# Three output groups instead of two in the statistics, convolution and output steps, and shifts of place in the expert rounds

## The edit

The statistics, convolution and output steps now run in `split_step`, which takes the side work at its places (`beside`). Their side work uses PSUM bank 3 alone, as the three-group form occupies banks 0 to 2 and 5 to 7 and the states bank 4. The filler products (`keep_clock`, 512 columns) go. `COPIES` goes from 3 to 2 in all three-group steps, the plain ones too. In the expert rounds the first product moves from place 8 to place 0, where a filler was; and VectorE's loop, which closed its turn after place 10, now closes it inside place 10, after that layer's sums and differences and before the rest of its work.

```diff
-PER_SLOT = (0, 2, 2, 1, 2, 1, 2, 1, 2, 2, 2, 1, 2, 1, 2, 1)
+PER_SLOT = (1, 2, 2, 1, 2, 1, 2, 1, 1, 2, 2, 1, 2, 1, 2, 1)
...
-EDGE = 11
+EDGE = 10
...
-COPIES = 3
+COPIES = 2
...
                 if slot == 0:
-                    mm(PS[6][:, :], CKH[:, 0:128], CKL[:, 0:TILE], start=True, stop=True)
                     at[0] = (g % NE) * MC if isinstance(g, int) else pe.snap((g % NE) * MC)
...
-            def keep_clock():
-                mm(PS[7][:, :], CKH[:, 0:128], CKL[:, 0:TILE], start=True, stop=True)
-
             def statistics(t, slot):
-                if 4 <= slot < 11 or slot == SLOTS - 1:
-                    keep_clock()
                 if slot < 4:
-                    r = mm(PS[5][:, bass.ts(slot, 128)], ONES[:, :], X[:, bass.ds(t * TILE + 128 * slot, 128)],
+                    r = mm(PS[3][:, bass.ts(slot, 128)], ONES[:, :], X[:, bass.ds(t * TILE + 128 * slot, 128)],
                            start=True, stop=True)
...
             def conv(t, slot):
-                if slot < CONV_START:
-                    keep_clock()
                 c = slot - CONV_START
...
-                    r = mm(PS[5][:, 0:NPOS], (CKL if k == 1 else CKH)[:, bass.ts(tap, 128)],
+                    r = mm(PS[3][:, 0:NPOS], (CKL if k == 1 else CKH)[:, bass.ts(tap, 128)],
                            (NPL if k == 2 else NPH)[:, dy:dy + HW, dx:dx + HW], start=(n == 0), stop=(n == 3 * TAPS - 1))
...
-            def split_step(s, opening):
+            def split_step(s, beside=lambda slot: None, r=0, opening=False):
                 for j in range(4):
                     pe.wait_ge(rk_s, 4 * s + j)
                     split_inject(1, IDV, CI[:, 3], True)
+                    beside(8 * r + 2 * j)
                     split_layer(s, j, 0, RH2, RL2, HA, opening and j == 0)
...
+                    beside(8 * r + 2 * j + 1)
                     if j < 3:
                         pe.wait_ge(rk_u, 4 * s + j + 1)
                         split_inject(0, IDU, CI[:, COEF_OF[j]], True)
...
+            with pe.Fori(0, B) as t:
+                for r in range(2):
+                    split_step(S_CONV + 2 * t + r, lambda slot, t=t: conv(t, slot), r)
...
-            def step(s, first, beside=lambda slot: None, r=0, layers=range(8)):
+            def step(s, first, beside=lambda slot: None, r=0, sums=range(8), rest=range(8)):
...
+                        if 2 * j + lay not in rest:
+                            continue
...
+            def opening_part(s, beside):
+                for r in range(2):
+                    step(s + r, False, beside, r, places(0, EDGE + 1, r), places(0, EDGE, r))
+
+            def closing_part(s, beside):
+                step(s + 1, False, beside, 1, places(EDGE + 1, SLOTS, 1), places(EDGE, SLOTS, 1))
...
-            rounds(S_STAT, NT, lambda t, opening: lambda slot: statistics(t, slot))
-            rounds(S_CONV, B, lambda t, opening: lambda slot: conv(t, slot))
...
+            with dve.Fori(0, B) as t:
+                for r in range(2):
+                    split_step(S_CONV + 2 * t + r, lambda slot: conv(t, slot), r)
+            for s in range(S_OUT, S_OUT + 2):
+                split_step(s)
```

More of the change, by code:

```diff
@@ L257, in split_count @@
         def split_count(s, j, lay):
-            return 8 * (s - S_PLAIN) + 2 * j + lay
+            return 8 * (s - S_STAT) + 2 * j + lay
         SIXTEEN_AT = (OFFSET, TILE + 2 * B, TILE + 4 * B, 2 * TILE)
@@ L727, in statistics @@
                         pe.wait_ge(st_sq, t + 1)
-                    r = mm(PS[6][:, bass.ts(q, 128)], ONES[:, :], SQ[:, 0, bass.ts(q, 128)], start=True, stop=True)
+                    r = mm(PS[3][:, bass.ts(q, 128)], ONES[:, :], SQ[:, 0, bass.ts(q, 128)], start=True, stop=True)
                     if q == 3:
@@ L783, in _ @@
             moe_tail(step, expert)
[L784 to L805, removed]
             def split_inject(lay, ident, what, start):
@@ L856, in split_step, with give, statistics_round @@
                     split_layer(s, j, 1, RHU[:, COEF_OF[j]], RLU[:, COEF_OF[j]], HB, False)
-            split_step(S_PLAIN, True)
-            with pe.Fori(S_PLAIN + 1, STEPS) as s:
-                split_step(s, False)
+            def give(i, slot):
+                q = slot - 2
+                if 0 <= q < OGB:
+                    if q == 0:
+                        pe.wait_ge(o_s, i + 1)
+                    r = nc.tensor.transpose(PS[3][:, bass.ts(q, 128)], FIRST_SUM[:, q], ID[:, :])
+                    if q == OGB - 1:
+                        r.then_inc(o_tr, 1)
+                if slot == 7:
+                    pe.wait_ge(o_c, i + 1)
+            def statistics_round(t, opening=False):
+                for r in range(2):
+                    split_step(S_STAT + 2 * t + r, lambda slot: statistics(t, slot), r, opening and r == 0)
+            pe.wait_ge(mo_x, GROUPS)
+            statistics_round(0, True)
+            with pe.Fori(1, NT) as t:
+                statistics_round(t)
+            pe.wait_ge(np_zero, 2)
+            with pe.Fori(0, B) as t:
+                for r in range(2):
+                    split_step(S_CONV + 2 * t + r, lambda slot, t=t: conv(t, slot), r)
+            with pe.Fori(0, OG) as i:
+                split_step(S_OUT + i, lambda slot, i=i: give(i, slot))
+            with pe.Fori(S_PLAIN, STEPS) as s:
+                split_step(s)
             pe.wait_ge(rk_hs, STEPS)
@@ L998, in statistics @@
                     act.wait_ge(st_var, t + 1)
-                    nc.scalar.copy(LV[:, bass.ts(t, TILE)], PS[6][:, :]).then_inc(cn_v, 1)
+                    nc.scalar.copy(LV[:, bass.ts(t, TILE)], PS[3][:, :]).then_inc(cn_v, 1)
             def conv(t, slot):
@@ L1008, in conv @@
                     act.wait_ge(cv_p2, t + 1)
-                    A(TMPC, PS[5][:, 0:NPOS], ACT.Identity, bias=CB[:, :], scale=1.0 / SCALE_C).then_inc(cv_y, 1)
+                    A(TMPC, PS[3][:, 0:NPOS], ACT.Identity, bias=CB[:, :], scale=1.0 / SCALE_C).then_inc(cv_y, 1)
             def step(s, first, beside=lambda slot: None, r=0):
@@ L1053, in split_step @@
                                 A(full, src, ACT.Tanh, scale=1.0 / scale).then_inc(rk_f, 1)
+                            beside(8 * r)
                             continue
@@ L1059, in split_step, with statistics_round, give @@
                             A(SPLIT_FULL[lay][:, sl], SPLIT_SUM[lay][:, sl], ACT.Tanh, scale=1.0 / scale).then_inc(sp_f[g], 1)
-            split_step(S_PLAIN, True)
-            with act.Fori(S_PLAIN + 1, STEPS) as s:
-                split_step(s, False)
+                        beside(8 * r + 2 * j + lay)
+            def statistics_round(t, opening=False):
+                for r in range(2):
+                    split_step(S_STAT + 2 * t + r, lambda slot: statistics(t, slot), r, opening and r == 0)
+            statistics_round(0, True)
+            with act.Fori(1, NT) as t:
+                statistics_round(t)
+            act.wait_ge(cn_v, NT)
+            nc.scalar.preload_act_table_set("natural_log_exp_and_others")
+            A(LV, LV, ACT.Ln, bias=EPS[:, 0:1]).then_inc(cn_v, 1)
+            nc.scalar.preload_act_table_set("exp_and_others")
+            act.wait_ge(cn_v, NT + 1)
+            with act.Fori(0, B) as t:
+                for r in range(2):
+                    split_step(S_CONV + 2 * t + r, lambda slot, t=t: conv(t, slot), r)
+            def give(i, slot):
+                if slot == 6:
+                    act.wait_ge(o_tr, i + 1)
+                    nc.scalar.copy(out_blocks(i, 0), PS[3][:, :]).then_inc(o_c, 1)
+            with act.Fori(0, OG) as i:
+                split_step(S_OUT + i, lambda slot, i=i: give(i, slot))
+            with act.Fori(S_PLAIN, STEPS) as s:
+                split_step(s)
             for i in range(OG):
@@ L1297, in statistics @@
                     tok = bass.ds(t * TILE + 128 * q, 128)
-                    r = TT(DD[:, tok], X[:, tok], PS[5][:, bass.ts(q, 128)], ALU.subtract)
+                    r = TT(DD[:, tok], X[:, tok], PS[3][:, bass.ts(q, 128)], ALU.subtract)
                     if q == 3:
@@ L1324, in state_end @@
                 TT(YB[:, :], PS[4][:, B:2 * B], YB[:, :], ALU.add).then_inc(rk_y, 1)
-            def step(s, first, beside=lambda slot: None, r=0, layers=range(8)):
+            def step(s, first, beside=lambda slot: None, r=0, sums=range(8), rest=range(8)):
                 for j in range(4):
                     for lay, hi in ((0, HA), (1, HB)):
-                        if 2 * j + lay not in layers:
-                            continue
-                        for h in range(2):
+                        for h in range(2) if 2 * j + lay in sums else ():
                             bank = PSUM[:, 2 * lay + h]
@@ L1336, in step @@
                                             AX.X, ALU.add).then_inc(rk_r, 1)
-                        if lay == 0 and j == 0 and not first:
+                        if lay == 0 and j == 0 and not first and 0 in sums:
```

(43 more changed lines are left out.)

## The program it belongs to

```python
x = x + linear_attention(layernorm(x))            # Wq, Wk, Wv, Wr
t = x as 4096 tokens
t = t + experts(layernorm(t))                     # 8 experts, top 2; gelu(t @ W1[e] + b1[e]) @ W2[e] + b2[e]
x = x + conv3x3_grouped(layernorm(x)) + bias      # 9 taps
t = x as (16 images, 256 positions, 128)
def f(z): return tanh(tanh(z @ W1.T + b1) @ W2.T + b2) @ W3.T + b3     # 128 -> 512 -> 512 -> 128
# from position 0 of each image, 255 sequential steps of Runge-Kutta 4:
y = y + dt * (k1 + 2 k2 + 2 k3 + k4) / 6
t = t + all 256 states
```

## Baseline

| | before |
|---|---|
| time, median of 3 | 2909.33 us |
| the profiled execution, its span | 2912.94 us, 2911.1 us |
| granted TensorE clock, mean of the span | 0.98 of full speed |
| busy: TensorE, weight load, VectorE, ScalarE, GpSimd | 97%, 83%, 83%, 52%, 20% |
| chain that ended last: TensorE, VectorE, ScalarE, issue | 92%, 4%, 2%, 2% |
| convolution steps, 1800 to 2130 us: TensorE, VectorE, ScalarE busy | 323.68, 269.50, 133.64 us; clock 1.00 |
| plain steps, 2170 to 2900 us: TensorE, VectorE, ScalarE busy | 726.13, 649.43, 383.81 us; clock 1.00 |

### Profiler output for the unedited kernel

One profiled execution on the slowest core, in us unless ns is written; L12 is line 12 of the kernel. 1 busy time (PEld: TensorE's weight loads), 2 busy tenths in 40 slices (PEclk: granted clock), 3 DMA queues, 4 the chain that ended last, 5 costly groups with the idle time before them and its releaser, 6 DMA issues.

```text
span 2911.1 us, 204519 instructions
## 1 busy us (share of the span) xinstructions
PE 2822.3 (97%) x80498; PEld 2406.9 (83%) x80498; DVE 2408.5 (83%) x13418; ACT 1521.8 (52%) x10124; POOL 585.3 (20%) x903
## 2 busy tenths in 40 slices
PE   7789999999999999999999999999999999999999
PEld 3468888888888888888888887888889999999998
DVE  4668888888888888888888887888888888888888
ACT  5445555555555565555554444444445555555554
POOL 5023323333233233233232000111110000000000
PEclk8779999999999999999999999999999999999999
DMA  3000000000000000000000000000000000000000
GB/s 117 0 8 16 11 11 14 11 12 13 11 14 11 11 14 11 11 14 11 11 14 8 1 0 1 0 0 0 0 17 0 0 0 0 0 0 0 0 0 14
DMA packets 21982, 28.21 MB, mean 10 GB/s; under 512 B 4384, under 2 KB 12896, under 8 KB 21544
## 3 DMA queue, kind: packets, MB, share of 16 engines
q1 hardware_dynamic: 21928, 27.48, 3.1%
HBM read 25.24 MB, written 2.23 MB: 9 GB/s over the span
## 4 chain that ended last, share of the span: by engine, by line
PE 92%; DVE 4%; ACT 2%; issue 2%; DMA 0%; SPq 0%; DVEq 0%; ACTq 0%; POOLq 0%; POOL 0%
PE PSUM L646 22%; PE PSUM L652 20%; PE PSUM L833 14%; PE PSUM L707 12%; PE PSUM L829 6%; PE PSUM L637 5%; PE PSUM L814 3%; PE PSUM L808 2%; DVE PSUM L1334 1%; PE PSUM L744 1%; PE PSUM L673 1%; ACT HA L1017 1%; PE PSUM L677 1%; PE PSUM L714 1%; PE PSUM L484 1%
## 5 line engine op out<-in xcount | busy, mean ns | idle before, releaser
L1334 DVE TENSOR_REDUCE PSUM<-PSUM 128x32 f32<-128x64 f32 x2912 | 624.4, 232 | 98.4 <-PE PSUM L652 52.3
L646 PEld LDWEIGHTS PSUM<-HA,RL 128*128 128x128 f16 x11648 | 396.6, 96 | 205.8 <-ACT HA L1017 194.9
L1018 ACT ACTIVATE PSUM<-PSUM 128x32 f32<-128x32 f32 x2912 | 562.2, 194 | 0.0
L1017 ACT ACTIVATE HA<-PSUM 128x32 f16<-128x32 f32 x1456 | 287.8, 198 | 469.0 <-DVE PSUM L1334 468.9
L1017 ACT ACTIVATE HB<-PSUM 128x32 f16<-128x32 f32 x1456 | 288.0, 199 | 467.4 <-DVE PSUM L1334 467.4
L646 PE MATMUL PSUM<-HA,RL 128*128 128x16 f16 x11648 | 512.1, 170 | 15.4 <-ACT HA L1017 7.6
L646 PE MATMUL PSUM<-HB,RLU 128*128 128x16 f16 x11648 | 511.4, 170 | 4.6 <-ACT HB L1017 0.2
L652 PE MATMUL PSUM<-HA,RH 128*128 128x32 f16 x11648 | 465.2, 177 | 0.0
L652 PE MATMUL PSUM<-HB,RHU 128*128 128x32 f16 x11648 | 464.4, 177 | 0.0
L415 POOL TENSOR_TENSOR G<-G 128x512 f16<-128x512 f32 x256 | 296.3, 1157 | 684.1 <-ACT G L990 684.1
L646 PEld LDWEIGHTS PSUM<-HB,RLU 128*128 128x128 f16 x11648 | 394.0, 96 | 47.9 <-ACT HB L1017 2.4
(11 more groups left out here) (293 smaller groups left out, 6932.0 us busy)
## 6 DMA issues: line engine op xcount, KB each, us to landing
G<-scores SPq DMA_DIRECT2D x64, 256.0 KB, 3.1
N<-in_x SPq DMA_DIRECT2D x8, 256.0 KB, 5.8
NHL<-in_w SPq DMA_DIRECT2D x1, 2048.0 KB, 10.4
STF<-in_w SPq DMA_DIRECT2D x1, 2048.0 KB, 15.1
out<-W2HL SPq DMA_DIRECT2D x8, 256.0 KB, 2.4
G<-in_r SPq DMA_DIRECT2D x1, 1024.0 KB, 5.3
R1K<-in_r SPq DMA_DIRECT2D x1, 256.0 KB, 2.7
R3F<-in_r SPq DMA_DIRECT2D x1, 256.0 KB, 5.5
```

The lines of the kernel that those rows point to most:

```text
L646: mm(out[m // 2][:, 2 * B * (m % 2):2 * B * (m % 2) + B], lo[:, k, m], src[:, k, 0], start=False, stop=False)
L1017: A(hi[:, 2 * h:2 * h + 2, 0], src, ACT.Tanh, scale=1.0 / scale).then_inc(rk_hi, 1)
L1018: A(full, src, ACT.Tanh, scale=1.0 / scale).then_inc(rk_f, 1)
L1334: v.tensor_reduce(bank[:, SUM:SUM + 2 * B].rearrange("p (m b) -> p m b", m=2), bank[:, 0:4 * B].rearrange("p (m c b) -> p m b c", m=2, c=2 ...
```

## On the chip

Change in run time: +0.64%.

The changed kernel takes 2928.90 us, the median of six runs (2926.71 to 2930.38), against 2909.11 us before: a ratio of 1.0064, 95% interval [1.0054, 1.0074], 19.8 us slower.

The account below looks back on a forecast made before the run. The prediction took latency from last product through sum and VectorE's difference to bound the three-group form. About 2 us won in the 52 steps, 6 in expert rounds, 0 in plain steps: 2909 - 8 = 2901 us, range 2876 to 2924.

Parts of the forecast that it names:

- The expert rounds: 64 expert rounds: a 512-column filler lost in a gap not full, VectorE's turn moved; 0.1 us per round, 6 us won.
- the lost filler: Expert rounds: losing a 512-column filler was to cost nothing, as its gap was not full.
- VectorE's turn in mid layer: Expert rounds: moves VectorE's branch away from the next sums; reason given for 0.1 us per round, 6 us.
- Two copies bring nothing to the plain steps: 73 plain steps: four products and the injections fit into a 0.49 us latency, so two copies instead of three gain 0.
- a wait for VectorE's difference: Three-group layers: last product at 2400.73, first product on VectorE's difference at 2401.22; this 0.49 us latency bounds them.
- The 52 steps with three groups: 16 statistics, 32 convolution, 4 output steps: net near 0, within 12 us either way, perhaps 2 us won.
- 25 us of shorter layers: The 52 steps: layers of 1.27 instead of 1.33 us, 0.06 us gained on each of 416 layers.
- overflow: Convolution: two products fit behind the shorter injection, not the longer; 0.9 us lost per image, 14 us in all.
- VectorE work: The 52 steps: side operations delay the sums, 0.25 us per image and 0.8 us per statistics tile, about 10 us lost.
- The clock: Plain steps, strongest way to the other side: granted clock a tenth lower, about 47 us lost, 2956 us; slower overall 0.22.

## Looking back

### Why the prediction was wrong

The forecast was 2901 us (range 2876 to 2924), a small gain; the kernel took 2928.9 us, 19.8 us more than before. Main cause: shifting one expert product from place 8 to place 0 of the expert round (two integration steps, 16 places), which puts register work and a wait in front of products that start a place. With the products back at their old places and the filler back, and everything else changed, the kernel took 2910.92 us against 2911.33 before (ratio 0.9999).

- **The expert rounds: the step that failed.** The prediction counted the lost filler at nothing, as its gap was not full, gave the product that takes its place no price at all, and gave 0.1 us a round, with VectorE's turn as its reason: 6 us won. The traces show 18.3 us lost in 64 rounds. That the gap had room for a product of that size was right; what was overlooked is that the filler's operands were fixed, while the product's addresses are worked out in registers on TensorE's own queue, at the entry into the loop, where nothing runs to hide it. From the injection (the product that opens the layer's sums) to this product it took 0.35 us, to the filler 0.07. With that one product on fixed addresses the entry into the round went from 1.627 back to 1.339 us and the rounds fell by 10.3 us; with only the old filler put on registers, they grew by 10.7 us in the kernel before.
- **The order behind it.** The prediction had no term for it. Having one product more done ahead made the product that waits for a bank the first of places 4 and 6, where ScalarE's signal and a register instruction of 60 ns stand in front of it with nothing to hide them; as the second it had them behind a streaming product. With the product for place 0 taken from place 2 instead, so that the order from place 3 on is the old one, both entries went back to about 1.338 us, and the rounds were 6.5 us shorter (kernel 2921.76 us). Together with the turn below this makes 10.3 + 6.5 + 0.9 = 17.7 of the 18.3 us.
- **VectorE's turn in mid layer: wrong in sign.** It was to move VectorE's jump away from the next sums, part of the 6 us. The jump did move, from 0.47 to 0.35 us after the first product of place 10. But the layer's last operation on VectorE (0.22 us), which had run before the jump, then stood behind it, and the next layer's first sum began 0.95 instead of 0.92 us after that product. With the products and the filler at their old places the shifted turn changed one interval from 1.443 to 1.460 us and the rounds by 0.9 us for the worse.
- **Two copies bring nothing to the plain steps: wrong.** The sum read 0.49 us between a stage's first layer and its second as a wait for VectorE's difference. It misread the row: the product at its end reads the high part alone and follows four others, which stand straight behind the injections (2401.12 us), so TensorE's queue is full but for 0.09 us. At these boundaries the injections fell from 0.28 to 0.24 us, and three of the four intervals in a step by 0.04 us. TensorE waits at the other boundaries, from one stage to the next, where the intervals grew by 0.02 to 0.03 us. With three copies instead of two in the changed kernel the plain steps took 742.60 us instead of 738.96: the copies are worth 3.6 us there. They won 5.0 us in all against the kernel before (10.21 to 10.14 us a step); the other 1.4 us are there with three copies too, and their cause was not tried.
  The Trainium skill, TensorE: Matmul & The Clock Gate, section Back-to-back issue gap, gives products of 1 to 64 columns an issue floor of about 25 ns. The trace agrees: the layer's products of 48 and of 32 columns start 25 ns apart alike (from 2437.32 and 2424.80 us on), and only the two wide injections gained from being cut, from 192 to 128 and from 96 to 64 columns (0.08 to 0.055 and 0.04 to 0.03 us to the next start).
- **The 52 steps with three groups: near in size, in part by luck.** Forecast near zero, about 2 us won, as 25 us of shorter layers against 24 us of overflow and VectorE work; measured 2.6 us lost (567.0 to 569.6 us over statistics, convolution and output). With three copies the same steps took 580.5 us, so 10.9 us of it hang on the two copies, which the sum credited only with making room for two convolution products. How overflow and VectorE's share divide was not measured.
- **The clock.** The way to the other side that was named, a lower granted clock in the plain steps, did not come: 1.00 there before and after. The time ended on that side for a reason that was not named.

The register instructions are seen in the trace as 153 and 57 ns on TensorE's queue; the weight load that needs them started 0.05 us after the second had ended, having waited 0.23 us. The Trainium skill, Advanced Engine Details and Errata, section Sequencer Loop, has control instructions executed by the sequencer itself ("If control instruction: start executing in ucode"). The profile, too, puts these two on the queue and not on the array.

One thing stays open: how ScalarE's signal and the register work divide the waits at places 4 and 6. That the entry into place 6 grew by 0.033 us more than that into place 4 (0.097 against 0.064 us) is not a later signal: ScalarE ended 0.002 to 0.003 us after the start of the injection's weight load at both. The register instruction for the wait's count ran 0.17 us ahead of the injection at place 4 (636.24 us) and 0.03 us ahead at place 6 (639.09 us), which may be the difference; it was not tried.

### What to carry to other kernels

A matmul whose address or wait depends on the loop's count was not equal to one of the same size with fixed operands (1.627 against 1.339 us for the entry into a round): its arithmetic runs on the same queue, in front of it. Put it behind a product that streams for as long, not first after a jump or a short injection, and when products are moved, look which of them becomes first in its gap. When a step alternates between two kinds of boundary, read both before calling it bound by latency, and check which result the product waits for that is taken for the end of a wait.

### What the runs showed of the hardware that was not expected

Two register instructions (153 and 57 ns) cost a place 0.288 us at the entry into a loop and 0.11 us at the next place, where TensorE's queue had run ahead of its products: the same arithmetic, little more than a third of the price. An address worked out behind another engine's signal, ahead of the first product of a place, cost 0.06 to 0.10 us, and nothing ahead of the second. At place 4 of the expert round the register instruction on TensorE's queue that waits for ScalarE started 0.037 to 0.038 us after ScalarE's operation had ended, in each of 60 rounds.
